# Two-layer decoder on eight cores: split projections, last weights in their own memory, filler products and new instruction orders

## What was changed

The fp32 operands of the projections (both projection weights, the context and the normalised input of each pair) are split into fp32r high and low parts, and all but the first chunk of the first pair use three fp32r products. The input rows are loaded ahead of the context. The last layer's weights get memory of their own and are loaded from group 5 on. Products of the high latents come first in `keys_values` and `queries`. Ten products on constants stand in the PE list, and 22 instead of 15 at the start. The constants' block is gone, its instructions stand at the head of GpSimd's. The last product, residual and store of the second pair are done in two halves of the columns. All four lists are new.

```diff
+WHOLE_CHUNKS = 1
...
-WARM_PRODUCTS = 15
-
-
-LAG = 3
+WARM_PRODUCTS = 22
+
+
+F1_GROUP = 5
...
+    ffn_output:1 context_project:7.0 context_project:7.1 keys_values:0 transpose_z:1 on_constants:10 context_keys:6
...
+    operand_high:0 operand_high:1 operand_high:2 operand_high:3 exp_k:0.0.0 exp_k:0.0.1 scale_value_output
+    operand_high:4 exp_q:0.0 exp_k:0.1.0 exp_k:0.1.1 copy_k:0.0.0 copy_k:0.0.1 exp_q:0.1 context_evacuate:0
...
+    layer_rstd:0 operand_low:0 operand_low:1 operand_low:2 operand_low:3 normalise_q:0.0 context_root:0
+    operand_low:4 normalise_q:0.1 context_root:1 layer_rstd:1 operand_low:5 normalise_q:0.2 weights:2
...
+    flat = latent_t[:].rearrange("p c t s k -> p (c t s k)")
+    k_weight, q_weight = ([f1_high_c[:, 2 * n + part, :] for part in range(2)] for n in range(2))
+    c_parts = [[flat[:, part * HIDDEN:(part + 1) * HIDDEN] for part in range(2)],
+               [f1_low_c[:, 0, :], kv_high[1][:, HIDDEN:]]]
+    x_parts = [[flat[:, (2 + part) * HIDDEN:(3 + part) * HIDDEN] for part in range(2)],
+               [f1_low_c[:, 1 + part, :] for part in range(2)]]
+    operands = [(wk_raw[:], k_weight, "wk_in", 16), (cn[0], c_parts[0], "c_in0", 16),
+                (wq_raw[:], q_weight, "wq_in", 16), (xn[0][:], x_parts[0], "xn_ready", 1),
+                (cn[1], c_parts[1], "c_in1", 16), (xn[1][:], x_parts[1], "xn_ready", 2)]
...
-    f1_loaded = [(raw_kq[0][:, 0:HIDDEN], raw_kq[0][:, HIDDEN:2 * HIDDEN]),
-                 (raw_kq[0][:, 2 * HIDDEN:], raw_kq[1][:, 0:HIDDEN]),
-                 (raw_kq[1][:, HIDDEN:2 * HIDDEN], raw_kq[1][:, 2 * HIDDEN:]),
-                 (raw_wo[0][:, 0:HIDDEN], raw_wo[0][:, HIDDEN:])]
-    f1_w = [w_kq[0][:, part, 0:HC * HIDDEN].rearrange("p (c n) -> p c n", c=HC) for part in range(2)]
-    uT = [[w_kq[0][:, part, (HC + k) * HIDDEN:(HC + k + 1) * HIDDEN] for part in range(2)] for k in range(HP)]
+    f1_weights = [f1_loaded[:, c, :] for c in range(HC - 1)] + [sq[:]]
+    f1_low_parts = [f1_low_c[:, c, :] for c in range(HC - 1)] + [f1_low_last[:]]
+    f1_scales = [w_in[:].rearrange("p c n -> p (c n)")[:, 0:HIDDEN], w_out[:], yn[:], yT[:]]
+    f1_w = [[f1_high_c[:, c, :] for c in range(HC)], f1_low_parts]
+    uT = [[w_kq[0][:, part, k * HIDDEN:(k + 1) * HIDDEN] for part in range(2)] for k in range(HP)]
...
+            load_x(0)
             load_c(0)
...
+            def next_kq(group):
+                for h in range(2):
+                    sp.wait_ge(S["kq_low"], PIECES * (group - 1) + (h + 1) * PIECES // 2)
+                    load_kq(sp, S, raw_kq, w_d, group, h)
+
+            next_kq(1)
...
+                if 1 < group < L1_KV:
+                    next_kq(group)
+                if group == F1_GROUP:
+                    sp.wait_ge(S["zt_done"], HP)
+                    for c in range(HC):
+                        load_f1(c)
...
-                        if group == L1_KV and h == 0:
-
-                            sp.wait_ge(S["kq_low"], PIECES * L1_KV)
-                            for c in range(HC - 1):
-                                load_f1(c)
-            sp.wait_ge(S["wo_low"], PIECES * (L1_KV - 1) + PIECES // 2)
-            load_f1(HC - 1)
...
+            def on_constants(count):
+
+                pe.wait_ge(S["k_exp"], 2 * HC * HP)
+                for _ in range(count):
+                    nc.tensor.matmul(sp_[:, 0:P], same_batch[:], same_batch[:], start=True, stop=True)
+
+            def latent_products(i, out, moving):
+
+                p = AT_STEP[i][1]
+                if i < 2 * HP:
+                    pe.wait_ge(S["z_high"], p + 1)
+                for c in range(HC):
+                    for part in range(2):
+                        nc.tensor.matmul(out, latent_t[:, c, p, 0, :], moving(part, c), start=(c + part == 0), stop=False)
+                if i < 2 * HP:
+                    pe.wait_ge(S["z_split"], p + 1)
+                for c in range(HC):
+                    mm = nc.tensor.matmul(out, latent_t[:, c, p, 1, :], moving(0, c), start=False, stop=(c == HC - 1))
+                return mm
+
+            def products_by_halves(banks, stationary, j, moving, done):
+
+                for n, (s_part, m_part) in enumerate(((0, 0), (0, 1), (1, 0))):
+                    for b in range(2):
+                        mm = nc.tensor.matmul(banks[b], stationary[s_part][rows(b), j * P:(j + 1) * P],
+                                              moving[m_part][rows(b), :], start=(n == 0), stop=(n == 2))
+                        if n == 2:
+                            mm.then_inc(S[done], 1)
...
+                if p > 0 or j >= WHOLE_CHUNKS:
+                    pe.wait_ge(S["operand_low"], 2 * p + 4)
+                    products_by_halves(query_banks, x_parts[p], j, q_weight, "q_proj")
+                    return
...
+                if p > 0 or j >= WHOLE_CHUNKS:
+                    pe.wait_ge(S["operand_low"], 3 * p + 2)
+                    at_least(pe, S["k_exp"], at_pair(p, j, 1) - 1)
+                    products_by_halves(kp, k_weight, j, c_parts[p], "k_proj")
+                    return
...
-                if i < 2 * HP:
-                    pe.wait_ge(S["z_split"], p + 1)
...
-                for c in range(HC):
-                    mm = three_products(nc, kvp[:, 0:256], [latent_t[:, c, p, part, :] for part in range(2)],
-                                        [kq(group, part, W_KV + c * 256, 256) for part in range(2)],
-                                        c == 0, c == HC - 1)
...
+            def operand_high(k):
+
+                whole, parts, ready, count = operands[k]
+                act.wait_ge(S[ready], count)
+                nc.scalar.activation(parts[0], whole, ACT.Copy).then_inc(S["operand_high"], 1)
...
-                if c == 0:
-
-                    act.wait_ge(S["q_done"], HP * (L1_KV - 1))
-                nc.scalar.activation(f1_w[0][:, c, :], f1_loaded[c][0], ACT.Copy).then_inc(S["w_high1"], 1)
+                nc.scalar.activation(f1_w[0][c], f1_weights[c], ACT.Copy).then_inc(S["w_high1"], 1)
...
+            nc.gpsimd.memset(ident[:], 0.0).then_inc(S["const_made"], 1)
+            nc.gpsimd.memset(consts[:, 0:LN_COL], -0.5)
+            nc.gpsimd.memset(consts[:, LN_COL:RMS_COL], LN_EPS)
+            nc.gpsimd.memset(consts[:, RMS_COL:MINUS_COL], L1_DH * RMS_EPS)
+            nc.gpsimd.memset(consts[:, MINUS_COL:], -1.0).then_inc(S["const_made"], 1)
+            pool.wait_ge(S["const_made"], 2)
+            nc.gpsimd.affine_select(out=ident[:], in_=ident[:], compare_op=ALU.not_equal, fill=1.0, base=0,
+                                    pattern=[[-1, P]], channel_multiplier=1).then_inc(S["const_made"], 1)
             chain = Chain(pool, S["pool_chain"])
+
+            def operand_low(k):
+
+                whole, parts, _, _ = operands[k]
+                pool.wait_ge(S["operand_high"], k + 1)
+                nc.gpsimd.tensor_tensor(parts[1], whole, plain(parts[0]), ALU.subtract).then_inc(S["operand_low"], 1)
...
-            def last_residual(k):
-
-                dve.wait_ge(S["uf_done"], k + 1)
+            def last_residual(k, half=None):
+
+                at = columns(half)
+                dve.wait_ge(S["uf_done"], k + 1 + (half or 0))
                 dve.wait_ge(S["x_shifted"], k + 1)
-                nc.vector.scalar_tensor_tensor(pair_of(xres, k), fp[k], ur[k][:, 1:2], shifted[k][:], ALU.mult,
-                                               ALU.add).then_inc(S["out_ready"], 1)
+                nc.vector.scalar_tensor_tensor(pair_of(xres, k)[:, at], fp[k + (half or 0)][:, at], ur[k][:, 1:2], shifted[k][:, at],
+                                               ALU.mult, ALU.add).then_inc(S["out_ready"], 1)
...
-        with nc.Block() as block:
-            @block.gpsimd
-            def _(pool):
-                nc.gpsimd.memset(consts[:, 0:LN_COL], -0.5)
```

More of the change, by code:

```diff
@@ L59 @@
[L59 to L73, removed]
@@ new lines @@
+    transpose_q:0.3.1 project_q:1.1 project_k:1.2 context:1.0 output:0 project_k:1.3 project_q:1.2 transpose_k:1.1.0
+    transpose_k:1.1.1 context_project:2.0 context_project:2.1 sum_squares:0 transpose_q:1.0.0 transpose_q:1.0.1
+    context:1.1 project_q:1.3 context_keys:2 transpose_k:1.2.0 transpose_k:1.2.1 context_project:3.0
+    transpose_q:1.1.0 widen_norm:0 context_project:3.1 transpose_q:1.1.1 context_project:4.0 transpose_k:1.3.0
+    context_project:4.1 transpose_y:0 transpose_k:1.3.1 context:1.2 context:1.3 router_and_low:0 context_keys:3
@@ new lines @@
+    transpose_q:1.2.0 transpose_q:1.2.1 mix:1 transpose_q:1.3.0 transpose_low:0 transpose_q:1.3.1 ffn_output:0
+    output:1 transpose_z:0 sum_squares:1 context_keys:4 context_project:5.0 context_project:5.1 widen_norm:1
+    context_project:6.0 context_project:6.1 transpose_y:1 context_keys:5 router_and_low:1 queries:0 transpose_low:1
+    ffn_output:1 context_project:7.0 context_project:7.1 keys_values:0 transpose_z:1 on_constants:10 context_keys:6
```

(133 more changed lines are left out.)

166 lines of the change are left out of this document (65 added, 101 removed).

## The computation

```python
x = x + linear_attention(layernorm(x), ctx)      # layer 0, Wq/Wk 64->512, softmax over features and positions
x = x + ffn_lora(layernorm(x))                   # router of 8 heads, rank 16
x = x + attention(layernorm(x), ctx)             # layer 1, 32 heads, 8 kv heads of 128, rms_norm of q and k
#   kv = concatenate([context, latents]); q = latents @ Wq; k = kv @ Wk; v = kv @ Wv
#   out = softmax(q k^T / sqrt(128)) v @ Wo
x = x + einsum('bsi,oi->bso', x, (w_q - 128) * scales)   # last layer, W 512 x 512, scales per block of 32
```

## Where the time went without the edit

| | us |
|---|---|
| lowest / median / highest of 3 runs | 274.41 / 292.03 / 292.6 |
| span of the profiled execution (its own time was not listed apart) | 273.6 |
| spans of the eight cores | 270.6 to 273.6 |

### One profiled run, no edit

The page is one execution under the profiler, slowest core; times in us unless marked ns, Lnnn a source line. Parts: engine busy times, 40 slices in busy tenths (PEclk is TensorE's granted clock), DMA queues, the critical chain, the costliest instruction groups (busy, mean ns, idle before and its releaser), DMA issues. The chain is left out here.

```text
span 273.6 us, 5106 instructions; the slowest of 8 cores (270.6 to 273.6 us)
## 1 busy us (share of the span) xinstructions
PE 256.5 (94%) x1716; PEld 211.8 (77%) x1716; DVE 176.7 (65%) x331; ACT 185.0 (68%) x499; POOL 163.1 (60%) x178
## 2 busy tenths in 40 slices
PE   5789999999998888889999999999999999997995
PEld 5556775489948767778988898899899898896873
DVE  0397897949455455856585756754595484977654
ACT  2068889888855448898876857686858868566320
POOL 1104745675885539898696897677914874041460
PEclk9999999999999999999999999999999999999799
DMA  3979900000000650364356353253039022385002
GB/s 94 289 234 302 338 17 1 2 0 2 0 2 2 174 212 8 119 217 158 116 162 224 88 183 115 68 204 115 1 83 291 16 77 79 94 188 178 1 2 77
DMA packets 9529, 31.02 MB, mean 113 GB/s; under 512 B 1568, under 2 KB 1824, under 8 KB 9504
## 3 DMA queue, kind: packets, MB, share of 16 engines
q1 hardware_dynamic: 9216, 30.17, 35.4%
q10 hardware_dynamic: 288, 0.52, 0.7%
HBM read 30.17 MB, written 0.52 MB: 112 GB/s over the span
## 5 line engine op out<-in xcount | busy, mean ns | idle before, releaser
L1031 POOL TENSOR_TENSOR l_wkq<-raw_kq,l_wkq 128x768 fp32r<-128x768 f32 x32 | 60.8, 1911 | 4.1 <-ACT l_wkq L878 4.1
L1056 POOL TENSOR_TENSOR p_norm<-p_exp,prec 128x512 f32<-128x512 f32 x16 | 17.4, 1090 | 20.2 <-DVE prec L1299 14.5
L1385 PE MATMUL tqp<-l_wo,oT 128*128 128x512 f32 x64 | 26.6, 416 | 0.1
L878 ACT ACTIVATE l_wkq<-raw_kq 128x768 fp32r<-128x768 f32 x32 | 26.3, 847 | 0.2
L1385 PE MATMUL op<-l_wkq,latent_t 128*128 128x512 f32 x64 | 26.1, 408 | 0.2 <-DVE qs L1284 0.2
L1387 PE MATMUL tqp<-l_wo,oT 128*128 128x512 f32 x64 | 25.8, 403 | 0.0
L1386 PE MATMUL tqp<-l_wo,oT 128*128 128x512 f32 x64 | 25.8, 403 | 0.0
L1386 PE MATMUL op<-l_wkq,latent_t 128*128 128x512 f32 x64 | 25.2, 393 | 0.0
L1387 PE MATMUL op<-l_wkq,latent_t 128*128 128x512 f32 x64 | 25.2, 393 | 0.0
L933 ACT ACTIVATE p_exp<-kp,bias 128x128 f32<-128x128 f32 x64 | 22.6, 369 | 1.7 <-DVE bias L1292 1.2
L991 POOL TENSOR_TENSOR qn<-qn,qrec 128x1024 f32<-128x1024 f32 x8 | 15.1, 1902 | 9.9 <-DVE qrec L1137 9.9
(11 more groups left out here) (253 smaller groups left out, 791.2 us busy)
## 6 DMA issues: line engine op xcount, KB each, us to landing
raw_kq<-in_l_w SPq DMA_DIRECT2D x16, 768.0 KB, 5.8
raw_kv<-in_l_w SPq DMA_DIRECT2D x8, 512.0 KB, 14.5
obuf<-in_l_w SPq DMA_DIRECT2D x8, 512.0 KB, 4.3
raw_wo<-in_l_w SPq DMA_DIRECT2D x8, 512.0 KB, 5.0
raw_kq<-in_f_wq SPq DMA_DIRECT2D x3, 256.0 KB, 9.0
raw_kq<-in_f_sc SPq DMA_DIRECT2D x3, 256.0 KB, 9.7
cn<-in_ctx SPq DMA_DIRECT2D x2, 256.0 KB, 6.8
xres<-in_x SPq DMA_DIRECT2D x2, 256.0 KB, 7.7
```

The costliest lines, as they stand in the source:

```text
L878: nc.scalar.activation(kq(group, 0, q * KQ_PIECE, KQ_PIECE), raw_piece(raw_kq, q, KQ_PIECE), ACT.Copy).then_inc(S["kq_high"], 1)
L1031: nc.gpsimd.tensor_tensor(kq(group, 1, q * KQ_PIECE, KQ_PIECE), raw_piece(raw_kq, q, KQ_PIECE), plain(kq(group, 0, q * KQ_PIECE, KQ_PIECE) ...
L1056: nc.gpsimd.tensor_tensor(pn[:], pe_[:], spread(prec[:], P), ALU.mult).then_inc(S["p_normed"], 1)
L1385: nc.tensor.matmul(out, stationary[0], moving[0], start=first, stop=False)
```

## Timing with the edit

New time over old: 1.0588, so slower.

| | before | changed |
|---|---|---|
| first series: lowest / median / highest of 5 | 274.41 / 292.03 / 292.64 | 290.76 / 292.1 / 304.74 |
| ratio of the first series | | 1.0588 [1.0498, 1.0679] |
| second series: median | 277.64 | 274.96 |
| ratio of the second series | | 0.9906 [0.9877, 0.9935] |
| third series, on another chip than the second: median | 274.66 | 273.04 |

Measured first, the change is 5.9% slower; the prediction was 265.5 us. Repeated without any edit in two more series, on two chips, the same kernel is 0.7% to 0.9% faster than the kernel before. A ratio leaves out executions in which one die alone is held at a lower clock; in the first series cores of both dies of the changed kernel were, so that clock is inside the 1.0588, while the medians over all five executions, 292.03 and 292.1 us, are level.

The account below looks back on a forecast made before the run. TensorE was taken to bound the second half's attention, left unchanged; gains elsewhere of 2.5 + 1.5 + 1.0 + 3.5 + 0.4 = 8.9 us off 274.4 us gave 265.5 us, range 260 to 271 us.

Parts of the forecast that it names:

- Three fp32r products in place of one fp32 product in the projections of layer 0: Linear attention's projections: a pair takes 0.69 us, 0.27 us less for each of 14; 2.5 us counted of 3.8 us.
- its rival (no overlap, 275 to 280 us): Projections: row halves do not overlap, a pair takes 1.38 us, 5.9 us more over 14; slower by over 2%: 0.05.
- Gaps around the change of stages: TensorE idle 1.8 us of one 10 us stretch; products begin one subtraction earlier, new orders fill gaps; 1.5 us won.
- The end: Last output weights land late; early last weights remove 1.8 us of idle TensorE and about 1.7 us of half-clock products.
- Halved last product and store: End of the kernel: last products and store done in halves give 0.4 us.
- Earlier start: Start of the kernel: constants without their own block and input asked for first bring it forward by 1 us.

## Looking back

### Why the prediction was wrong

The prediction was 265.5 us, 3% faster; measured was 292.1 us, 5.9% slower by the ratio, and 0.7% to 0.9% faster where the clock was full or nearly so. Two things stand between, and the first is the main cause of the measured outcome.

**The granted clock, not the work, made 292 us.** In the profiled execution cores 0, 1, 6 and 7 had 0.81 of the full clock for about 157 to 159 us and took 286 to 289 us; cores 2 to 5 ran the same instructions at 0.987 to 0.994 and took 268 to 271 us. The slowest core is the metric, so some 18 us (288.8 against 271.2) come from that clock. Repeated unedited in two more series, on two chips, it took 274.96 us and 273.04 us at the median, ratios 0.9906 and 0.9930. The kernel before meets the same clock: later executions of it of 304.84 and 308.24 us have a die at 0.82 to 0.86. Three of its five times in the first series are 292.0 to 292.6 us too, without the clocks of their cores being listed. This is the first step that failed: the prediction had no term for this clock and took the kernel before at its lowest time, 274.4 us, though the median beside it stood at 292.03. The Trainium skill, "TensorE: Matmul & The Clock Gate", Part 1, tells of a peak-current limiter that takes a die to 13/16 of the clock, 81.2%, once three of its cores run dense matmuls. The level agrees with the 0.81 here. The reach does not, and the measurement decides: cores 0 and 1 had it while cores 2 and 3 of the same die, equally busy, had 1.00, and in most executions no core had it for long. Open stays why it fell on all five executions of the changed kernel in the first series: elsewhere it fell on 2 of 18 of the unedited changed kernel and 2 of 51 of the kernel before, too few to tell the rates apart. Neither the split projections nor any other part of the change was shown to bring it on.

**The work itself got 1.6 to 2.7 us shorter (medians; ratios 0.9930 and 0.9906), not 8.9 us.** Point by point:

- *Three fp32r products in place of one fp32 product in the projections of layer 0, 2.5 us.* Right, a little small: with whole fp32 projections put back the kernel took 278.23 us instead of 274.96, 3.3 us. The two row halves do overlap: a pair of products follows its predecessor by 0.79 us, down from 0.96 (the prediction had 0.69), so its rival (no overlap, 275 to 280 us) did not come about.
- *Gaps around the change of stages, 1.5 us gained by latent high parts first and new orders.* This is the second step that failed: the stage from layer 0's last output product to layer 1's first got 2.4 us longer (47.68 us, from 45.26). The new ScalarE list splits the last context weights before it copies the second pair's rows, so GpSimd's 2.34 us subtraction starts 0.07 us ahead of VectorE's normalisation of those rows. The normalisation then takes 2.55 us instead of 0.55, TensorE stands idle 2.8 us, and on most cores the granted clock falls to half behind it (a mean of 0.83 over the next 10 us on the core shown). With the copy put back ahead of the split, one swap, the normalisation took 0.55 us, the clock stayed full on all cores and the ratio to the kernel before was 0.9811. With the gap only filled by ten products on constants the normalisation was as slow, the clock stayed, and the kernel took 272.53 us instead of 274.96. So of the 1.0% to 1.2% (about 3 us) that the swap gives, the filler alone gives 0.8%, and the intervals of the two overlap. The loss is the clock that fell, hardly the idle time: on three cores of the kernels without the swap the 2.8 us gap was there, the clock stayed at 1.00, and the stage took 46.07 or 46.08 us, against 45.97 to 46.18 us with the swap (one more such core took 47.59 us, with other waits 25 us behind the gap, and two met the 0.81 inside the stage). What stays is 0.7 to 1.0 us over the kernel before even with the swap, so the forecast gain is absent from this stage at the full clock too; which of the new orders costs that was not tested. The change's own ten products on constants stand behind the gap, not in it. The Trainium skill, "SBUF — State Buffer", "Who interferes with whom", says that VectorE and GpSimd share a port pair, that whichever starts first holds it for its whole instruction, and that a `tensor_scalar` can be of the kind that needs it. The pair of rows, GpSimd's from 85.49 us for 2.34 us and VectorE's from 85.56 us for 2.55 us, agrees: the subtraction ends at 87.83 us and the normalisation 0.28 us later.
- *The end, 1.8 us of idle and 1.7 us of slow products, by fetching the last layer's weights early.* The idle time went as foreseen (TensorE busy 9.96 of 10 us, from 8.16). The slow products were read off core 7 of the kernel before, the slowest of its profiled execution; core 0 had the stall too (TensorE busy 8.37 of 10 us) at a clock of 1.00, and no other core shows a fall there. With the last weights late again the kernel took 275.26 us instead of 273.04: 2.2 us, not 3.5. And the landing of the output weights was not all: in that run 3.2 us of VectorE's scaling of the last weights held the chain, and the clock stayed full behind the stall.
- *Halved last product and store, 0.4 us.* Not tested alone. The end stage is 0.5 us shorter, but it and the output products of layer 1 together are 2.3 us shorter, and the late weights alone give 2.2 us of that back, so little is left for the halves.
- *Earlier start, 1 us.* The first projection products start at 8.22 us, from 8.62, on the two cores compared: 0.4 us. Layer 0 ends 3.4 us earlier, of which the split accounts for about 3. Not tested alone either.

With the measured sizes, 3.3 us for the split, 2.2 us for the early weights and -2.4 us for the change of stages, the sum is 3.1 us, near the 3.3 us between the spans of the two cores compared (270.9 and 267.6 us).

### What to carry to other kernels

Read the spans and granted clocks of all cores before a word on the change: a metric that is the slowest of eight cores can move by 18 us with no work behind it, and a median far above the lowest time of the kernel before is the warning. When lists are reordered, look for an operation whose duration changed at equal shape; a large GpSimd subtraction that becomes free to start just ahead of a VectorE operation on the critical path can make that one last as long as the subtraction. Judge the gap that this leaves on TensorE by the granted clock behind it: here 2.8 us of idle time cost about 0.1 us where the clock stayed full, and mostly 1.5 to 2.8 us where it fell to half. Both cures worked, filler products in the gap and the swap that puts the step that releases the GpSimd work behind the critical one; the swap also takes the gap away.

### What the runs showed of the hardware

- A granted clock of 0.81 for 157 to 159 us on a pair of cores cost about 18 us of span in a kernel whose TensorE is busy 94% to 96% of the time; it came on pairs (0 and 1, 6 and 7) while the other pair of each die ran at the full clock but for 3.4 or 6.8 us at half, and it ended at 189 us on cores 0 and 1, with TensorE busy 10.0 of 10 us both before (180 us) and after (200 us). On another chip the same level came in stretches of 3 to 15 us.
- A 128x512 fp32 normalisation on VectorE takes 0.55 us alone and 2.55 us when a 2.34 us GpSimd subtraction started 0.07 us before it; it took 2.55 to 2.57 us on all eight cores in each of the six traces of the changed kernel without the swap, and 0.55 us on all eight in the two traces in which the subtraction starts later.
- 2.8 us of idle TensorE were followed by a granted clock of 0.5 for 3.4 or 6.8 us on 34 of 40 cores, in five traces, and by no fall on the other six; with the idle time at 0.79 us, or the gap filled with products, it did not fall on any of 16.
